# Loads and splits moved in a fused attention and feed-forward layer: block in halves, later splits, Wo's parts spread

## What was changed

Four things are moved. `wpart` and the steps behind it (`oready`, `ctload`, `xrload`, `xbo`) get other numbers of units, and `marks` one more point. The third block of the second batch is split two products later. The fifth entry of `PARTS` (four parts to be added) is loaded by a table of its own, `TAKEN_4`. Block 0 is loaded in two halves, and TensorE waits for the second half only at its third slice of four.

```diff
--- before.py
+++ after.py
@@ -29,6 +29,7 @@
 FIRST = [(0,), (1,), (2, 3), (4, 5), (6, 7)]
 PARTS = [[(0, 0)], [(1, 1), (0, 1), (0, 0)], [(1, 1), (0, 1)], [(0, 1), (0, 0)], [(1, 1), (0, 1), (0, 0), (1, 0)], [(1, 0)], [(1, 1)]]
 TAKEN = [0, 2, 4, 6, 8, 10, 11, 11, 11]
+TAKEN_4 = [0, 2, 4, 6, 7, 9, 11, 11, 11]
 PLACE = [(0, 1, 2, 3, 4, 5, 6), (1, 2, 4)]
 WHOLE = (0, 3, 5, 6)
 
@@ -153,8 +154,8 @@
                 defer(5, "nload", 1, 3)
             if c == B * KT - 1 and what == 1 and half == 1:
                 for n in range(4):
-                    defer(1 + n, "wpart", 0, n)
-                defer(12, "oready", 0)
+                    defer((1, 3, 11, 12)[n], "wpart", 0, n)
+                defer(14, "oready", 0)
             yield from bank()
             for k in range(KT):
                 step("qk", c, what, half, k)
@@ -194,13 +195,13 @@
 
         if b == 0:
             for n in range(4):
-                defer(1 + n // 2, "wpart", 1, n)
-            defer(14, "oready", 1)
+                defer(5 + 2 * n, "wpart", 1, n)
+            defer(17, "oready", 1)
             until("qkst", B * KT - 1, 1, 1)
-            defer(6, "ctload", 1)
-            defer(8, "xrload", 2)
-            defer(18, "xbo", 2)
-            defer(20, "ctload", 2)
+            defer(14, "ctload", 1)
+            defer(15, "xrload", 2)
+            defer(25, "xbo", 2)
+            defer(27, "ctload", 2)
         for t in range(TT):
             n = TT * b + t
             for half in range(2):
@@ -312,7 +313,7 @@
             until("qkst", 0, what, half)
     step("ones")
 
-    marks = [(0, 104), (66, 382), (130, 670), (190, 956), (238, 1184), (262, 1280), (326, 1566), (390, 1854), (432, 2046), (456, 2144), (512, 2376)]
+    marks = [(0, 104), (66, 382), (130, 670), (190, 956), (238, 1184), (262, 1280), (326, 1566), (390, 1854), (432, 2046), (456, 2144), (464, 2166), (512, 2376)]
 
     def target(s):
         for (s0, w0), (s1, w1) in zip(marks, marks[1:]):
@@ -454,7 +455,7 @@
         if i < 3:
             then(2 + 2 * i, 5, ("nload", 3, 2 * i + 2), ("nload", 3, 2 * i + 3))
     for m, at_, hi, lo in ((0, (NU - 1, 1), (NU - 1, 3), (NU - 1, 4)), (1, (NU - 1, 2), (NU - 1, 4), (NU - 1, 5)),
-                           (2, (NU - 1, 4), (NU - 1, 6), (NU, 0))):
+                           (2, (NU - 1, 4), (NU, 0), (NU, 1))):
         then(*at_, ("bload", PLACE[1][m]))
         then(*hi, ("bhi", 1, m))
         then(*lo, ("blo", 1, m))
@@ -525,8 +526,9 @@
             step("hsp", v + 2)
         if v == 0:
             step("hin", 3)
+        taken = TAKEN_4 if q < 6 and len(PARTS[q + 1]) == 4 else TAKEN
         if q < 6:
-            for f in range(TAKEN[j], TAKEN[j + 1]):
+            for f in range(taken[j], taken[j + 1]):
                 if q or f > 1:
                     step("tload", CH * (q + 1) + f)
                     if len(PARTS[q + 1]) > 1:
@@ -626,6 +628,13 @@
     return of_block(b, PLACE[b].index(q))
 
 
+def block_parts(q):
+
+    if q not in WHOLE:
+        return []
+    return [slice(0, 2), slice(2, 4)] if q == 0 else [slice(0, 4)]
+
+
 def of_down(q, j, n=0):
 
     return (0, 0, DP, 2 * DP, 4 * DP, 5 * DP, 6 * DP)[q] + (2 * j + n if q == 3 else j) + 1
@@ -683,7 +692,7 @@
         "d_ys0", "d_ys1", "d_ys2", "a_e", "v_e", "d_bs", "a_bh", "v_bl", "d_g0", "d_g1", "g_s", "a_gh", "v_gl",
         "p_g", "a_x", "v_po", "a_sl", "v_h", "g_hs", "v_ms", "g_t", "a_th", "v_tl", "a_sh", "v_sl", "a_dx", "v_dp", "g_y", "d_out", "p_y", "v_one"] + [f"d_x{t}" for t in range(4)] + [f"d_t{i}" for i in range(CH)] + [f"d_a{q}" for q in range(7)]
 SEMS += [f"d_wo{half}{n}" for half in range(2) for n in range(2)]
-SEMS += [f"d_b{q}" for q in range(7)] + [f"d_h{i}" for i in range(3)] + [f"d_yi{i}" for i in range(4)] + [f"d_n{t}" for t in range(TT)]
+SEMS += ["d_bk"] + [f"d_b{q}" for q in range(7)] + [f"d_h{i}" for i in range(3)] + [f"d_yi{i}" for i in range(4)] + [f"d_n{t}" for t in range(TT)]
 
 
 def program(nc, x, wqkv, bqkv, wo, bo, wgu, wt, wd, ident, out):
@@ -1002,12 +1011,14 @@
                     for i, (w, x_) in enumerate(terms):
                         r = of_operand(u, w)
                         pe.wait_ge("v_gl", r)
-                        if b and x_ in WHOLE:
-                            pe.wait_ge(f"d_b{x_}", 32)
-                        else:
+                        if not (b and x_ in WHOLE):
                             pe.wait_ge("v_bl", of_block_of(b, x_))
                         sl = (r - 1) % RING
                         for k in range(4):
+                            if b and x_ in WHOLE and k == 0:
+                                pe.wait_ge(f"d_b{x_}", 32)
+                            elif b and x_ == 0 and k == 2:
+                                pe.wait_ge("d_bk", 32)
                             m = product3(bk[:, :], gh[sl][:, k, :], gl[sl][:, k, :], bh[x_][:, k, :], bl[x_][:, k, :], 4 * i + k,
                                          4 * i + k == 4 * len(terms) - 1)
                     m.then_inc(s["p_g"], 1)
@@ -1793,9 +1804,11 @@
                     q, = at_
                     sp.wait_ge("d_bs", 176 * 4)
                     sp.wait_ge("p_g", block_free(1, q))
-                    copy((bl if q in WHOLE else braw)[q][:, :, :], b_d[:, q, :, :], f"d_b{q}")
-                    if q in WHOLE:
-                        copy(bh[q][:, :, :], b_d[:, 7 + WHOLE.index(q), :, :], f"d_b{q}")
+                    if q not in WHOLE:
+                        copy(braw[q][:, :, :], b_d[:, q, :, :], f"d_b{q}")
+                    for n, k in enumerate(block_parts(q)):
+                        copy(bl[q][:, k, :], b_d[:, q, k, :], f"d_b{q}" if n == 0 else "d_bk")
+                        copy(bh[q][:, k, :], b_d[:, 7 + WHOLE.index(q), k, :], f"d_b{q}" if n == 0 else "d_bk")
 
                 elif what == "gin":
                     u, = at_
```

## The program it belongs to

```python
def attn(x):                       # x: (2, 1024, 1024)
    qkv = x @ qkvw + qkvb          # 32 heads, hd = 32
    probs = softmax(q @ k.T * hd ** -0.5)
    return (probs @ v) @ ow + ob
def ffn(x):
    return (silu(x @ W_gate.T) * (x @ W_up.T)) @ W_down.T   # F = 2752
x = x + attn(layernorm(x))
x = x + ffn(layernorm(x))
```

## The kernel as it stood

| | us |
|---|---|
| median of 3 runs | 3058.1 (3057.67 to 3060.13) |
| profiled execution | 3057.83 |
| its span | 3056.0 |
| TensorE matmuls busy | 2988.3 (98%) |
| VectorE busy | 2313.7 (76%) |
| ScalarE busy | 1663.4 (54%) |
| GpSimd busy | 1173.0 (38%) |

### One profiled run, no edit

One profiled execution on the slowest core, in us unless ns is written; L12 is line 12 of the kernel. 1 busy time (PEld: TensorE's weight loads), 2 busy tenths in 40 slices (PEclk: granted clock), 3 DMA queues, 4 the chain that ended last, 5 costly groups with the idle time before them and its releaser, 6 DMA issues.

```text
span 3056.0 us, 39069 instructions
## 1 busy us (share of the span) xinstructions
PE 2988.3 (98%) x13728; PEld 2342.8 (77%) x13728; DVE 2313.7 (76%) x3415; ACT 1663.4 (54%) x3039; POOL 1173.0 (38%) x848
## 2 busy tenths in 40 slices
PE   7999999998999999999999999999999999999999
PEld 7777777766777777776667878888878888888787
DVE  6899989898899898998797478866566556555653
ACT  2578777777788877787676043333333333332221
POOL 0234334333444344343332234444344444435630
PEclk9999999999999999999999999999999999999999
DMA  3334333343353534444744836532442223757874
GB/s 118 114 105 133 103 123 118 112 150 93 110 154 109 152 119 132 153 121 135 228 143 133 273 111 204 188 112 103 182 169 103 104 104 116 243 184 248 261 241 134
DMA packets 301923, 453.83 MB, mean 149 GB/s; under 512 B 31712, under 2 KB 175200, under 8 KB 291872
## 3 DMA queue, kind: packets, MB, share of 16 engines
q1 hardware_dynamic: 301728, 451.34, 46.5%
HBM read 306.00 MB, written 144.70 MB: 147 GB/s over the span
## 4 chain that ended last, share of the span: by engine, by line
PE 82%; DVE 11%; DMA 2%; ACT 2%; issue 1%; POOL 1%; SPq 1%; ACTq 0%; DVEq 0%
PE ps L865 19%; PE ps L866 19%; PE ps L867 19%; PE ps L937 6%; PE ps L956 6%; PE ps L968 6%; PE ps L973 6%; DVE mx L1316 4%; DVE pl L1338 3%; DVE wl L1288 1%; POOL traw L1587 1%; ACT ph L1096 1%; SPq L1602 1%; ACT pu L1095 1%; PE ps L898 1%
## 5 line engine op out<-in xcount | busy, mean ns | idle before, releaser
L1095 ACT ACTIVATE pu<-ps 128x512 f32<-128x512 f32 x1024 | 617.0, 603 | 331.7 <-PE ps L956 328.8
L1519 POOL TENSOR_TENSOR pl<-pu,ph 128x512 fp32r<-128x512 f32 x315 | 425.6, 1351 | 935.3 <-ACT ph L1096 934.9
L1316 DVE TENSOR_REDUCE mx<-ps 128x1 f32<-128x512 f32 x1024 | 696.6, 684 | 106.5 <-PE ps L937 96.3
L1096 ACT ACTIVATE ph<-ps 128x512 fp32r<-128x512 f32 x1024 | 615.9, 601 | 0.0
L1338 DVE TENSOR_TENSOR pl<-pu,ph 128x512 fp32r<-128x512 f32 x709 | 548.8, 775 | 53.1 <-ACT ph L1096 49.2
L865 PE MATMUL ps<-bh,gh 128*128 128x512 f32 x1208 | 472.1, 391 | 6.4 <-DVE bl L1401 2.5
L867 PE MATMUL ps<-bl,gh 128*128 128x512 f32 x1208 | 471.4, 390 | 0.0
L866 PE MATMUL ps<-bh,gl 128*128 128x512 f32 x1208 | 471.2, 390 | 0.0
L937 PE MATMUL ps<-kst,qst 96*128 96x512 f32 x1024 | 414.9, 405 | 21.1 <-DVE mx L1316 16.6
L956 PE MATMUL ps<-qst,kst 98*128 98x512 f32 x1024 | 409.1, 400 | 5.2 <-ACT ph L1096 3.1
L968 PE MATMUL ps<-ph,vt 128*65 128x512 f32 x1024 | 411.4, 402 | 0.6 <-ACT uu L1102 0.6
(11 more groups left out here) (142 smaller groups left out, 5243.0 us busy)
## 6 DMA issues: line engine op xcount, KB each, us to landing
graw<-in_wgu SPq DMA_DIRECT2D x42, 1024.0 KB, 5.0
sraw<-a_d SPq DMA_DIRECT2D x56, 704.0 KB, 4.9
wraw<-in_wqkv SPq DMA_DIRECT2D x24, 1024.0 KB, 5.0
qst<-q_d SPq DMA_DIRECT2D x192, 128.0 KB, 2.9
kst<-k_d SPq DMA_DIRECT2D x192, 128.0 KB, 3.1
a_d<-hs SPq DMA_DIRECT2D x88, 256.0 KB, 2.2
traw<-in_wd SPq DMA_DIRECT2D x77, 256.0 KB, 5.2
tt<-in_wd SPq DMA_DIRECT2D x77, 256.0 KB, 5.3
```

What stands on the lines that cost most here:

```text
L1095: e.activation(pu[sl][:, :], bk[:, :], ACT.Exp, scale=SCALE).then_inc(s["a_p"], 1)
L1096: e.activation(ph[sl][:, :], bk[:, :], ACT.Exp, scale=SCALE).then_inc(s["a_ph"], 1)
L1316: e.reduce_max(mx[:, j % 2, t, half:half + 1], ps[2 + bank_of["a", j, t, half]][:, :], AX.X).then_inc(s["v_mx"], 1)
L1519: e.tensor_tensor(pl[sl][:, :], pu[sl][:, :], ph[sl][:, :], ALU.subtract).then_inc(s["g_pl"], 1)
```

## On the chip

Run time stayed within half a per cent, down by 0.22%.

| | before | after |
|---|---|---|
| median, us (13 runs each) | 3057.88 | 3050.37 |
| lowest to highest, us | 3054.12 to 3060.13 | 3046.52 to 3054.95 |
| profiled execution, us | 3057.83 | 3051.18 |
| its span, us | 3056.0 | 3049.4 |
| TensorE matmuls busy, us | 2988.3 | 2984.3 |

The ratio after to before is 0.9978, with a 95% interval of 0.997 to 0.9985: faster by 0.22%, 7.5 us by the medians. Matmul lines of the kernel before, 865, 937 and 956, are 874, 946 and 965 after.

The account below looks back on a forecast made before the run. TensorE, busy 98% of the span, was taken to bound the kernel. Feed-forward's 7.5 us plus 5 us at the end of the second batch's projections gave 12.5 us, from 3058.1 to 3045.6 us, range 3039 to 3055.

Parts of the forecast that it names:

- the feed-forward's term: Feed-forward's three disturbed slices: 45 missing matmuls, 9.8 us, of which 7.5 us was counted as won back.
- Faster by over 0.2%: Whole kernel: the case that the change makes it faster by over 0.2%, chance 0.74.
- TensorE bounds the kernel, and only its disturbed stretches can be won back: Whole kernel: TensorE is busy 98% of the span; only idle stretches or those at a lower granted clock can be regained.
- Attention, 5 us forecast of 11.2: End of the second batch's projections: waits of 4.0 and 2.1 us plus 5.1 us of lowered clock; 5 us counted.
- The reason given: End of the second batch's projections: the same megabytes pass the same queue, only spread wider, so less than half counted.
- Block in halves: Feed-forward: the first product needs half of each load, so the 1.8 us wait for the first whole block should go.
- Third split later: Feed-forward: the split behind the last gate slice frees ScalarE and VectorE, so operand sums come in time; wait of 2.1 us.
- Fewer sums ahead of the fifth split: Feed-forward's last stage: fewer POOL sums should take away the 2.1 us wait for a hidden split, with a 0.83 clock slice.
- Slower: Output projection lacks work while VectorE holds attention back; two new 3.9 us stalls, about 3066 us; slower has chance 0.05.

## Review

### Why the prediction was right on the direction and wrong on the feed-forward's term

The forecast was 3045.6 us in a range of 3039 to 3055; the kernel took 3050.4, 7.5 us below 3057.9 instead of 12.5. Faster by over 0.2% was given 0.74: the ratio is 0.22% lower, with an interval of 0.15 to 0.3%, so that border was passed narrowly.

**The main cause of the gain, the larger of two, is the order of SyncE's issues at the end of the second batch's projections.** With the attention's moves alone the kernel was faster by 0.13% (ratio 0.9987, 0.9978 to 0.9996), about 4.0 us, and TensorE's wait of 4.0 us for a head's keys was gone; with the feed-forward's moves alone by 0.09% (0.9991, 0.9982 to 1.0), about 2.8. The sum, 6.8 us, is within the interval of the whole. The intervals of the two parts overlap, so that the first is the larger is likely and not shown by time alone. The profiles agree with it: the gate stage begins at 1785.2 to 1788.5 us in the four with all of attention's moves, and at 1790.2 and 1791.6 in the two with none.

**TensorE bounds the kernel, and only its disturbed stretches can be won back: right.** The gain is found in them: the waits for the heads' keys (4.0 us) and for the block (1.8 us) are gone.

**Attention, 5 us forecast of 11.2: right in size, partly by luck.** The 5 was a rough halving. The gate stage began 4.6 us earlier in the profile. The keys' loads, which landed 9.9 us after issue, landed in 4.1, since two of Wo's parts stood ahead of them instead of five. The reason given, that the same bytes pass in nearly the same stretch, was only half of it. The bytes did fill the queue: the DMA engines were fully busy from 1490 to 1520 us after as well, and a wait of 2.6 us for a head's maxima stayed. But what counted was what stands behind what. With Wo's parts spread and the contexts loaded as early as before, the maxima waited 11.7 us and the whole gain, the feed-forward's too, was lost (ratio 0.9998, 0.9989 to 1.0007). With the contexts late and Wo's parts as before, the keys' wait stayed 4.2 us (ratio 0.9997, 0.9988 to 1.0006). So late contexts are needed, by the total time; that Wo's spread is needed too rests on the keys' wait. The forecast had treated the contexts as one more load. Some of it is given back further on: from 1440 to 1700 us TensorE's waits for VectorE's `mm`, a head's maxima, were 0.2 us before and 1.8 after. The new point of `marks` was in every run with Wo's parts spread and in none without, so its share, in the gain or in these waits, stays open.

**Feed-forward, 7.5 us forecast of 9.8: this is the step that failed.** The forecast priced three places (near 2215, 2225 and 2865 us) by the 45 matmuls they lacked in one execution; the same slices after lack 9, 7 and 20, that is 36. Nine matmuls at 0.217 us are 2.0 us. Timed alone the part gave 2.8 us. Two things were wrong: it took the lowered clocks of that execution for a fixed price, and it took each wait for one that goes when its cause is moved, while two of the three left another wait behind. Term by term:

- Block in halves, 1.8 us forecast: right. The wait was 1.8, 1.6 and 1.5 us in the three profiles without the halves; with them it is gone in three (also with the third split put back as it was), and 0.3 and 0.5 us of it remain in two.
- Third split later, 2.1 us of waiting and its lowered clock forecast: half right on the wait, wrong on the clock. With the halves alone, TensorE's waits here were 3.2, 0.6 and 0.3 us; with the later split they are 1.0, 0.7 and 0.5. But VectorE is busy 9.23 of 10 us in that slice, against 8.28 before. Its order was changed and its work was not, and in front of that queue another wait opens. The forecast took a split that no longer blocks for one that costs nothing. The lowered clock was no part of the price: in the two other profiles without the feed-forward's moves the waits are there (4.7 us each, with the block's) and the granted clock stays at 1.00. The gate stage took 839.7, 839.3 and 838.6 us in the three profiles without these moves, 837.0 with the halves and without the later split, and 837.1, 836.1, 837.8 and 837.7 with both.
- Fewer sums ahead of the fifth split, 2.1 us and a lowered clock forecast: it took away the wait that it aimed at, and another came one step later. With the old table TensorE waits 232 us after the down stage's start in all three profiles (2.1, 2.8 and 2.3 us), with the new one 239.5 us after it in all four (2.9, 1.1, 1.4 and 1.5 us), and the stage took 422.1, 422.6 and 420.9 us with the old, 422.7, 419.6, 420.0 and 419.9 with the new: 1.3 us less by the means. What the forecast had not seen is the queue. TensorE waits for the remainder of a hidden slice, whose load stands in SyncE's order behind weight loads that are themselves held until GpSimd has made its sums. The new table took one weight load from in front of one hidden slice. The next slice stands behind the same loads as before and goes out no earlier, so that TensorE, no longer held at the first, waits at the second. With the second slice's load issued ahead of the last weight load, the wait there was gone, another of 0.2 us was all that was left, and the down stage took 418.7 us, while GpSimd did the same work. In the trace of before the hint was there, in the wait's name:

```profile
PE ps L865 <- DVE sl L1464: 2.1, 1, 2.1
```

The releaser is VectorE's `sl`, the hidden slice's, and not `tl`, the weights'.

**Slower was given 0.05, and its mechanism** (the output projection without work, new stalls of 3.9 us each, a wait with its lowered clock) did not come. The stall of 2.9 us with a lowered clock that the profile after shows is in the down stage.

In all, 7.5 us of gain against 12.5, and nearly all of the difference is in the feed-forward's term.

### What to carry to other kernels

One engine that issues every load is a queue, and small loads that gate the critical path (here 4 KB of maxima, or one hidden slice) belong ahead of large ones that are needed later. Before a stall is laid on the engine that computes the operand, look at when the load behind that operand was issued and what stood in front of it. When one wait is taken away, look at the next operand in line: the engine now comes to it sooner, and its load may be no earlier than before. When an engine's work is moved and not reduced, and it is busy 80 or 90% of the stretch, don't count the whole wait: here about half of it went, and less than that of the time. A lowered clock behind a wait of 2 us, seen in one profile, is not a price that the change can be sure to win back.

### What the runs showed of the hardware

**An issue can cost microseconds.** SyncE needed 6.71 us for two stores in the kernel before, 5.84 with the contexts in front, and 0.98 in the kernel after, each time the same pair:

```profile
1505.29 6.71 SPq L1602 DMA_DIRECT2D c_d<-uu  x2
```

```profile
1499.91 0.98 SPq L1613 DMA_DIRECT2D c_d<-uu  x2
...
1504.23 0.64 SPq L1613 DMA_DIRECT2D qst<-mh  x1
1504.92 0.64 SPq L1613 DMA_DIRECT2D qst<-ml  x1
1505.61 3.18 SPq L1613 DMA_DIRECT2D ct<-n_d  x2
```

The profile names no wait for it. It happens where loads of 512 KB have just been issued, and in the kernel after the slow issue (3.18 us for the contexts) comes behind the maxima. That outstanding loads hold the issue back is inferred from this order and was not measured by itself.

**The DMA engines' ceiling.** From 2200 to 2220 us the kernel before moves 420 and 424 GB/s with a busy share of 1.01; the kernel after 424. The Trainium skill, DMA: Bandwidth & Descriptors, "Where 436 GB/s comes from", has a fabric ceiling of 435 GB/s, and the trace agrees: these windows lie about 3% under it.

**The same wait does not always lower the clock.** Some 20 us into the gate stage TensorE waits 2.3 or 2.4 us for VectorE in all eight profiles, and the clock falls to 1.2 GHz after it in four of them (0.57 of full speed in the second row below, 1.00 in the last). Windows of the kernel before and of the kernel after, each with the wait in the first row:

```profile
1806.00:1810.00 4.00, 1.68 (x8) 1.08 (x7) 4.00 (x3) 0.00 (x0) 3.92 (x3) 1.00 0.00 0
1810.00:1814.00 4.00, 4.00 (x12) 3.14 (x11) 3.30 (x4) 0.66 (x2) 2.15 (x2) 0.57 0.02 4
```

```profile
1801.00:1805.00 4.00, 1.68 (x8) 1.09 (x7) 4.00 (x4) 0.00 (x0) 3.92 (x3) 1.00 0.00 0
1805.00:1809.00 4.00, 4.00 (x18) 3.31 (x19) 3.72 (x4) 0.24 (x1) 2.57 (x2) 1.00 0.02 4
```

12 matmuls against 18 in 4 us: 0.57 of the clock for 4 us, 1.7 us lost. So about 1.7 us of the 6.6 between the two profiles is chance and not the change (the other 0.9 of the gate stage's 2.6 is what the change of batches near 2200 us gave, less a wait of 1.0 us for VectorE's `gy` at 1971 us that the profile of before has not), and it may be part of why single executions of one kernel spread over 8 us. The Trainium skill, TensorE: Matmul & The Clock Gate, "What's actually happening", says that the gate follows TensorE's recent activity and that its monitor runs freely, not from the kernel's start; a wait that lowers the clock in some executions only agrees with that.
